# Attention values of a pair of heads, moved from the start of the even step to the odd step before it

**Trace summary.** One profiled execution on the slowest core, in us unless ns is written; L12 is line 12 of the kernel. 1 busy time (PEld: TensorE's weight loads), 2 busy tenths in 40 slices (PEclk: granted clock), 3 DMA queues, 4 the chain that ended last, 5 costly groups with the idle time before them and its releaser, 6 DMA issues.

```text
span 2456.6 us, 36955 instructions
## 1 busy us (share of the span) xinstructions
PE 2405.5 (98%) x13080; PEld 2066.2 (84%) x13080; DVE 1741.2 (71%) x3603; ACT 1495.6 (61%) x3213; POOL 573.1 (23%) x476
## 2 busy tenths in 40 slices
PE   8999999999999999999999999999999999988998
PEld 6888888888888888888888888888888888877886
DVE  4566666766777775666777776666877777788886
ACT  5656556655666665655665665656655666656774
POOL 3211101220122122221121231311212111264552
PEclk9999999999999999999999999999999999999999
DMA  8354444444423245333323245335232333342233
GB/s 312 121 166 146 150 165 144 158 141 152 132 91 104 88 146 192 131 114 121 108 89 103 99 173 185 118 99 193 90 101 84 125 127 123 129 135 69 103 112 112
DMA packets 168981, 322.36 MB, mean 131 GB/s; under 512 B 20320, under 2 KB 78432, under 8 KB 166240
## 3 DMA queue, kind: packets, MB, share of 16 engines
q1 hardware_dynamic: 168800, 320.00, 38.4%
HBM read 250.74 MB, written 69.21 MB: 130 GB/s over the span
## 4 chain that ended last, share of the span: by engine, by line
PE 87%; DVE 6%; ACT 3%; issue 1%; POOL 1%; DVEq 0%; POOLq 0%; ACTq 0%
PE ps L739 27%; PE ps L605 10%; PE ps L759 8%; PE ps L622 5%; PE ps L589 5%; PE ps L827 5%; PE ps L713 3%; PE ps L673 3%; PE ps L676 3%; PE ps L675 3%; PE ps L674 3%; PE ps L677 3%; PE ps L799 2%; PE ps L703 2%; PE ps L779 2%; PE ps L788 1%
## 5 line engine op out<-in xcount | busy, mean ns | idle before, releaser
L739 PE MATMUL ps<-wvo,outT 128*128 128x512 f32 x3072 | 740.5, 395 | 3.3 <-DVE outT L1242 3.3
L739 PEld LDWEIGHTS ps<-wvo,outT 128*128 128x128 f32 x3072 | 569.1, 188 | 128.6 <-issue 15.6
L1364 DVE TENSOR_TENSOR y<-ps,y 128x512 f32<-128x512 f32 x512 | 334.0, 682 | 103.2 <-PE ps L739 98.7
L968 ACT ACTIVATE prob<-ps,nmax 128x512 f32<-128x512 f32 (+3 forms) x512 | 266.5, 524 | 179.9 <-DVE nmax L1289 171.0
L605 PE MATMUL ps<-cq,wabs 128*128 128x512 f32 x1152 | 292.1, 398 | 2.9 <-DVE outT L1242 2.0
L975 ACT ACTIVATE prob<-prob,rinv 128x512 f32<-128x512 f32 (+3 forms) x512 | 246.2, 552 | 57.5 <-DVE rinv L1541 57.5
L1657 POOL TENSOR_TENSOR r_turn<-r_turn,sin 128x512 f32<-128x512 f32 x64 | 82.1, 1283 | 844.7 <-ACT r_turn L947 844.7
L1289 DVE TENSOR_REDUCE nmax<-ps 128x1 f32<-128x512 f32 (+3 forms) x512 | 251.6, 491 | 17.5
L605 PEld LDWEIGHTS ps<-cq,wabs 128*128 128x128 f32 x1152 | 210.0, 188 | 45.5 <-issue 3.6
L759 PE MATMUL ps<-pT,kv 128*128 128x512 f32 (+1 forms) x1152 | 233.9, 356 | 4.6 <-DVE y L1364 4.6
L759 PEld LDWEIGHTS ps<-pT,kv 128*128 128x128 f32 x1152 | 196.6, 188 | 40.8 <-DVE y L1364 5.3
(11 more groups left out here) (174 smaller groups left out, 4562.8 us busy)
## 6 DMA issues: line engine op xcount, KB each, us to landing
wvo<-keep_o SPq DMA_DIRECT2D x192, 512.0 KB, 4.4
wabs<-keep_q SPq DMA_DIRECT2D x288, 192.0 KB, 3.0
keep_o<-wvo SPq DMA_DIRECT2D x64, 512.0 KB, 5.5
wv_raw<-wvp SPq DMA_DIRECT2D x16, 1152.0 KB, 6.8
keep_q<-wabs SPq DMA_DIRECT2D x96, 192.0 KB, 2.8
pw_raw<-wdm SPq DMA_DIRECT2D x30, 512.0 KB, 3.6
wq_raw<-wqp SPq DMA_DIRECT2D x32, 256.0 KB, 2.6
y<-x SPq DMA_DIRECT2D x4, 2048.0 KB, 9.6
```

What stands on the lines that cost most here:

```text
L739: last = nc.tensor.matmul(dst, outT[oi][:, p % 2, hh, P * i:P * i + P], wvo[wi][:, hh, SEQ * g:SEQ * g + SEQ], start=(hh == 0 and c == 0), ...
L968: nc.scalar.activation(prob[:, PCOL[i]:PCOL[i] + P * (i + 1)], ps[:, bk, c0:c0 + P * (i + 1)], ACT.Exp, bias=nmax[:, i:i + 1], accum_out=r ...
L1364: nc.vector.tensor_tensor(dst, full(name), dst, ALU.add).then_inc(drained[bank_of(name)], 1)
```

**Starting point.**

| what | before |
|---|---|
| median of 3 runs | 2458.21 us |
| the profiled execution's own time | 2458.39 us |
| its span | 2456.6 us |
| TensorE busy | 2405.5 us (98%) |
| VectorE busy | 1741.2 us (71%) |
| ScalarE busy | 1495.6 us (61%) |
| GpSimd busy | 573.1 us (23%) |
| values' matmuls (L759) | 233.9 us, x1152 |
| outputs' matmuls (L739) | 740.5 us, x3072 |
| TensorE's share of the chain that ended last | 87% |

**Computes.**

```python
q_lat = jnp.einsum('bhsd,hdr->bhsr', q_nope, wuk)
scores = (jnp.einsum('bhsr,btr->bhst', q_lat, c_kv)
          + jnp.einsum('bhsd,btd->bhst', q_rope, k_rope[:, 0])) / jnp.sqrt(jnp.float32(DN + DR))
scores = jnp.where(causal, scores, jnp.finfo(scores.dtype).min)
probs = jax.nn.softmax(scores, axis=-1)
out_lat = jnp.einsum('bhst,btr->bhsr', probs, c_kv)      # the values: "av" in the kernel
out = jnp.einsum('bhsr,hdr->bhsd', out_lat, wuv)
return out.transpose(0, 2, 1, 3).reshape(b, s, H * DV) @ w_out
```

**Change tried.** The values of pair p, their copies to the high part of outT on ScalarE and the subtractions for its low part on VectorE all move from the start of step 2p + 2 to step 2p + 1. On TensorE they stand behind the scores (and behind the absorbed weights in the first batch), ahead of the projections and outputs. On ScalarE the two copies stand between the exponentials and the normalisation of head n + 1; in step N - 1, which has no head to come, ahead of other work. On VectorE the two subtractions stand behind the reciprocal of the row sums. The order of the ring's banks is changed to match.

```diff
@@ ring_uses(n)
-    if n % 2 == 0 and 2 <= n <= N:
-        out += [("av", n // 2 - 1, k) for k in range(2)]
     turns = [(t[0], n) for t in TPARTS if 0 <= n < N]
...
     for m in queries_in(n)[1:]:
         out += query_uses(m)
+    if n % 2 and 0 < n < N:
+        out += [("av", n // 2, k) for k in range(2)]
     out += [("pj",) + key for key in pieces_in(n)]
@@ TensorE, step(n)
-                    if n % 2 == 0 and 2 <= n <= N:
-                        values(n // 2 - 1)
                     if n % 2:
                         for m in queries_in(n)[:1]:
                             queries(m)
...
                     for m in queries_in(n)[1:]:
                         queries(m)
+                    if n % 2 and 0 < n < N:
+                        values(n // 2)
                     for key in pieces_in(n):
                         project(*key)
@@ ScalarE, step(n)
-                    if n % 2 == 0 and 2 <= n <= N:
-                        values_high(n // 2 - 1)
...
+                    if n == N - 1:
+                        values_high(n // 2)
                     turned_rows(n)
...
                     if n >= 0:
                         absorbed_high(n)
+                    if n % 2 and 0 < n < N - 1:
+                        values_high(n // 2)
                     if 0 <= n + 1 < N:
                         normalise(n + 1)
@@ VectorE, step(n)
-                    if n % 2 == 0 and 2 <= n <= N:
-                        values_low(n // 2 - 1)
...
                         nc.vector.reciprocal(rinv[:], rsum[:]).then_inc(inv_done, 1)
+                    if n % 2 and 0 < n < N:
+                        values_low(n // 2)
                     for k in queries_in(n)[1:]:
                         queries_low(k)
```

**Predicted.** TensorE, busy for 98% of the span, was taken to bound the kernel. The terms -6.5 + 1.3 + 3 were put at about -2 to -3 us of 2458.2, giving 2455.5 us, range 2449 to 2461.

**Outcome.** The kernel needs nearly the same time, 0.20% more.

The changed kernel takes 2463.15 us (median of 20 runs, 2461.91 to 2464.51) against 2458.02 us before (20 runs, 2457.00 to 2459.92): 5.1 us slower, a ratio of 1.0020, 95% interval 1.0013 to 1.0027. The forecast was 2455.5 us, with a range of 2449 to 2461.

The account below looks back on a forecast made before the run.

Parts of the forecast that it names:

- That nothing but waits would change: On TensorE: no instruction is taken away, 18 matmuls per pair move one step earlier, so only waits come or go.
- What an odd step could lose: In odd steps, values behind the scores need this step's pT; most wait for nothing, late ones a few tenths; 3 us.
- strongest case for a slower kernel: Late pT holds values 0.15 us more per odd step, late outT holds outputs' banks: 2465 us; slower by over 0.2%: 0.14.
- The wait for pT, put at 3 us over 64 steps: Values in odd steps wait for low parts of pT, ended at 1432.2 against scores at about 1431.9 when sampled; 3 us.
- The gain, 6.5 us: TensorE's waits for the values' banks and for outT, 9.9 us at most, about two thirds counted on: -6.5 us.
- The last pair, 3.3 us less 1.3 us: At the end, the last outputs' 3.3 us wait for outT goes; the last values wait about 1.3 us for turned probabilities.
- ScalarE's copies ahead of the normalisation: In odd steps, two 0.6 us copies precede normalisation; 3.6 us of values fill the gap, so the next turning isn't held up.

**Why the prediction was wrong.**

The main cause: the kernel became slower because, in twelve of the 64 odd steps, TensorE's second output waited for the PSUM bank that the pair's values had just taken. (Five banks are used in turn, the ring: a product takes the next bank and waits until the use five places back has been copied out.) Moving the values ahead of the cross values had pushed the cross values back by 3.6 us of matmuls; VectorE's cross sums, which stand ahead of the drain of the values in its order, sat idle for 2.34 us behind them, and the bank came free too late. Each such step lost 0.6 to 0.9 us, the twelve together 8.1 us. With the cross values put back ahead of the pair's values, on TensorE and in the ring, the kernel took 2455.38 us, 7.8 us less than the 2463.15 us of the changed kernel, and the twelve waits were gone.

Point by point:

- **That nothing but waits would change.** Right: TensorE makes the same 13080 matmuls, and its idle time grew from 51.1 to 54.6 us of a span that is 4.9 us longer. The other 1.4 us are counted as busy (2406.9 us against 2405.5) without being work: the profile shows 0.4 us of wait in most of the twelve places where 0.6 to 0.7 us was lost.
- **What an odd step could lose.** This is the step that failed. The forecast looked at one odd step, at when the turned probabilities (pT) and the scores were ready there, and put all that the odd steps could lose (3 us) on the values' own wait for pT; the banks of the outputs stood at nothing in its sum. It did not write out the new order of the banks for a step that has cross values too. There the order is the two halves of the values, the two halves of the cross values, then the outputs, and the second output needs the bank of the values' first half, five places back, drained on VectorE behind the cross sums. Its strongest case for a slower kernel did name late parts of the values (outT) that hold the outputs' banks, but tied them to lateness of pT, 0.15 us in each of 64 steps; it is 0.6 to 0.9 us in twelve, and the lateness comes from the cross values. That its 10 us is near the measured 8 is luck.
- **The wait for pT, put at 3 us over 64 steps.** Too large, and no steady loss. The 6.1 us that the profile shows are four places, 1.6 us in steps 35, 67 and 99, and 1.3 us at the last pair. In those three steps TensorE stood for nearly the same time before (4.6 us in three waits), then for the bank that an addition to y held: the late engine is VectorE both times, and only the name of what it is late with has changed. When VectorE made the low part of pT first, the kernel took 2462.20 us, 0.95 us less, and the steps were 0.7 us shorter in the profile. The forecast took 1431.9 us for the end of the scores in its sample; that is the first of the last three matmuls, and the next product began at 1432.02, so pT (1432.2) was 0.2 us behind the scores there, not 0.3.
- **The gain, 6.5 us.** This was two thirds of three waits that were to go: 4.6 us of the values for their banks, 2.0 us of the queries and 3.3 us of the last outputs for outT. Mis-sized. All three are gone from the list, but the 4.6 us came back as 4.8 us of waits for pT in the same steps, and two of the queries' waits (0.8 us each) turned into waits of 1.2 us for the turned keys, k_turn. A wait that vanishes by name is not a gain; what counts is how much earlier the next steps start, and that was 0.4 us once in each later batch.
- **The last pair, 3.3 us less 1.3 us.** Right in mechanism, too small. (The sum takes the 1.3 us twice, as its reason for counting on two thirds and as a term.) With only the last pair moved the kernel took 2455.47 us, 3.3 us less than the 2458.73 us of before beside it. The wait had a second price that its row doesn't hold: the clock behind it was granted at 0.57 from 2171 to 2175 us, and the 24 matmuls took 7.31 us where 5.64 is usual. The Trainium skill, "TensorE: Matmul & The Clock Gate", section "What's actually happening", has an idle array clocked at 1.2 GHz instead of 2.4; the granted clock of 0.57 behind this wait agrees.
- **ScalarE's copies ahead of the normalisation.** Right: with the cross values put back the steps lose nothing, though ScalarE still makes its two copies there. TensorE waited once for a normalised row more than before, 0.6 us at step 127.

The account closes: 8.6 us lost up to step 126 (8.1 in the twelve steps, 0.5 at the start, the rest cancelling) less 3.7 us at the end is 4.9 us, the difference of the spans. Why 0.5 us is lost at the start, where no instruction moved, is not shown. Of the 3.7 us about 0.8 us is the clock behind a wait of 4.5 us after the last step, granted at 0.83 over the next 10 us and at 0.74 before; the four other kernels had 0.72 to 0.83 there, so nothing shows that the change itself brings this part.

One attempt to cure the stall on VectorE shows how tight this is. With the drain of the values put ahead of the cross sums the twelve waits went, but the kernel took 2460.38 us: the normalisation's reciprocal now stood behind ScalarE's copies, the turned keys came 1 us later, and two waits of 1.22 us became 2.24 and 2.23 us, the second with a clock of 0.58 behind it that cost another 1.6 us.

**What to carry to other kernels.**

When uses of a shared ring change places, write the new order out for every kind of step, also for those that carry side work, and ask of each claim which engine drains the bank and what stands ahead of that drain in the engine's order. A producer moved forward pushes its neighbours back; a consumer of those neighbours that waits in order holds everything behind it, also the drain of what was moved. And read the gain of a removed wait from the offset between two traces a step later, not from the list of waits: in this kernel nearly half of the waiting that vanished (4.6 of 9.9 us) only changed its name.

**What the runs showed of the hardware.**

The price of a TensorE wait was not its length alone, and its length alone did not tell the price. A wait of 3.25 us in the kernel before was followed by a granted clock of 0.57 (2171 to 2175 us), and 24 matmuls took 7.31 us where 5.64 is usual. One of 2.23 us, with the low part of outT ahead of the cross sums, was followed by 0.58 (1462.5 to 1466 us), and nine matmuls took 3.88 us. But one of 2.24 us in that same execution left the clock at 1.00 (932 to 936 us), and the same nine matmuls took 2.32 us. Waits of 1.22 us (1464 to 1468 us) and 1.3 us (2164 to 2168 us) in the changed kernel were followed by 1.00. Ahead of the two waits of 2.2 us TensorE had been about equally busy (10.00 of 10 us from 1450 to 1460, 9.83 of 10 from 920 to 930); what made the difference these runs don't show.
